# GpSimd takes the residuals of the exponents in blocks of 512 columns instead of 1024

### Which function is being tuned?

```python
qkv = tokens(_gn(x)) @ w_qkv.T                    # (B, 1024, 3 * 384)
q, k, v = qkv.reshape(B, N, 3, 8, 48).transpose(2, 0, 3, 1, 4)
attn = softmax(einsum('bhnd,bhmd->bhnm', q, k) * 48 ** -0.5)
out = einsum('bhnm,bhmd->bhnd', attn, v)
return x + from_tokens(out @ w_proj.T + b_proj)
```

### Which lines change?

GpSimd issues one instruction for each block of 512 columns, with a wait for that block's exponent, instead of one for two blocks with a wait for the second. The count in `lows_before` goes by blocks, and TensorE waits for the residual in every step instead of in every second step where GpSimd made it. Which engine makes which block stays as it was.

```diff
@@ lows_before
         if low_by_dve(g):
             return sum(low_by_dve(f) for f in range(g + 1))
-        return sum(not low_by_dve(f) for f in range(0, g + 1, 2))
+        return sum(not low_by_dve(f) for f in range(g + 1))
@@ values, TensorE
-                if low_by_dve(g) or g % 2 == 0:
-                    pe.wait_ge(plo_dve if low_by_dve(g) else plo_pool, lows_before(g))
+                pe.wait_ge(plo_dve if low_by_dve(g) else plo_pool, lows_before(g))
@@ GpSimd
-            for g in range(0, STEPS, 2):
+            for g in range(STEPS):
                 if not low_by_dve(g):
                     r = g % PRING
-                    pool.wait_ge(p_ready, g + 2)
-                    nc.gpsimd.tensor_tensor(p_lo[:, r:r + 2, :], p_f[:, r:r + 2, :], p_hi[:, r:r + 2, :], ALU.subtract)\
-                        .then_inc(plo_pool, 1)
+                    pool.wait_ge(p_ready, g + 1)
+                    nc.gpsimd.tensor_tensor(p_lo[:, r, :], p_f[:, r, :], p_hi[:, r, :], ALU.subtract).then_inc(plo_pool, 1)
```

### What does the profiler show before the change?

The page is one execution under the profiler, slowest core; times in us unless marked ns, Lnnn a source line. Parts: engine busy times, 40 slices in busy tenths (PEclk is TensorE's granted clock), DMA queues, the critical chain, the costliest instruction groups (busy, mean ns, idle before and its releaser), DMA issues. The chain is left out here.

```text
span 214.0 us, 4846 instructions; the slowest of 8 cores (212.5 to 214.0 us)
## 1 busy us (share of the span) xinstructions
PE 187.2 (88%) x1832; PEld 108.8 (51%) x1832; DVE 170.6 (80%) x365; ACT 144.6 (68%) x274; POOL 108.9 (51%) x66
## 2 busy tenths in 40 slices
PE   0076799899999999999999899998998988799993
PEld 0063243563566565646565556654554545467641
DVE  3579958768569856798989799899699989988653
ACT  2063655557588878877778789897987986759210
POOL 8808970003718366554555755957659554433000
PEclk9999589999999999999999999999999999999998
DMA  6990012400113340000013304000000000000025
GB/s 128 282 322 3 0 38 59 128 0 3 39 42 75 70 109 5 3 2 0 6 37 77 107 4 95 19 5 2 3 0 3 0 3 0 0 6 3 0 98 196
DMA packets 6303, 10.55 MB, mean 49 GB/s; under 512 B 1160, under 2 KB 2312, under 8 KB 6280
## 3 DMA queue, kind: packets, MB, share of 16 engines
q1 hardware_dynamic: 6280, 10.24, 17.9%
HBM read 3.93 MB, written 1.57 MB: 26 GB/s over the span
## 5 line engine op out<-in xcount | busy, mean ns | idle before, releaser
L948 POOL TENSOR_TENSOR p_lo<-p_f 128x1024 f16<-128x1024 f32 x43 | 85.8, 2001 | 79.0 <-ACT p_f L611 78.8
L611 ACT ACTIVATE p_f<-score_ps,score_scale 128x512 f32<-128x512 f32 x128 | 88.2, 698 | 28.3 <-PE score_ps L482 26.9
L762 DVE CUSTOM_DVE_ANT_0 pair_max<-sm_ps,excess 128x512 bf16<-128x512 f32 x64 | 43.8, 684 | 20.6 <-ACT excess L633 12.8
L496 PE MATMUL o_ps<-v_sb,p_f 128*128 128x97 f16 x512 | 52.4, 205 | 0.0
L481 PE MATMUL score_ps<-qx,kx 97*128 97x512 f16 x128 | 48.3, 378 | 2.2 <-DMA qx<-max_t 2.2
L498 PE MATMUL o_ps<-v_sb,p_lo 128*128 128x49 f16 x512 | 49.5, 184 | 0.0
L482 PE MATMUL score_ps<-qx,kx 96*128 96x512 f16 x128 | 48.6, 379 | 0.0
L496 PEld LDWEIGHTS o_ps<-v_sb,p_f 128*128 128x128 bf16 x512 | 41.7, 97 | 11.5
L776 DVE TENSOR_TENSOR p_lo<-p_f 128x512 f16<-128x512 f32 x42 | 45.8, 1098 | 0.0
L498 PEld LDWEIGHTS o_ps<-v_sb,p_lo 128*128 128x128 f16 x512 | 38.9, 96 | 11.4
L633 ACT ACTIVATE excess<-sm_ps 128x512 f32<-128x512 f32 x64 | 38.3, 599 | 6.5 <-PE sm_ps L464 6.5
(11 more groups left out here) (136 smaller groups left out, 251.7 us busy)
## 6 DMA issues: line engine op xcount, KB each, us to landing
kx<-qk SPq DMA_DIRECT2D x12, 192.0 KB, 3.3
p_f<-w_qkv_t SPq DMA_DIRECT2D x3, 576.0 KB, 9.3
x_res<-x SPq DMA_DIRECT2D x6, 256.0 KB, 5.5
out<-x_res SPq DMA_DIRECT2D x6, 256.0 KB, 2.1
qx<-qk SPq DMA_DIRECT2D x12, 96.0 KB, 2.3
wp_st<-w_proj_t SPq DMA_DIRECT2D x1, 576.0 KB, 10.6
kx<-qk SPq DMA_DIRECT2D x4, 128.0 KB, 2.4
qx<-qk SPq DMA_DIRECT2D x4, 64.0 KB, 2.0
```

The costliest lines, as they stand in the source:

```text
L496: nc.tensor.matmul(bank[:, q * VW:q * VW + 2 * D + 1], p_hi[:, r, c], v_sb[:, mt, u, 0:2 * D + 1], start=(mt == 0 and q == 0), stop=False, ...
L611: nc.scalar.activation(p_f[:, g % PRING, :], score_ps[g % RING][:], ACT.Exp, scale=score_scale[:, 0:1]).then_inc(p_ready, 1)
L762: nc.vector.tensor_tensor_reduce(pair_max[:, k % 2, :], sm_ps[1][:], excess[:, k % 2, :], 1.0, LEAST, ALU.add, ALU.max, max_row[:, n % 2, ...
L948: nc.gpsimd.tensor_tensor(p_lo[:, r:r + 2, :], p_f[:, r:r + 2, :], p_hi[:, r:r + 2, :], ALU.subtract)\
```

### How long did it take before?

| what | value |
|---|---|
| median of 3 runs | 216.41 us (215.9 to 218.01) |
| the profiled execution's own time | 215.45 us |
| its span, slowest of 8 cores | 214.0 us (212.5 to 214.0) |
| TensorE busy | 187.2 us, 88% |
| VectorE busy | 170.6 us, 80% |
| ScalarE busy | 144.6 us, 68% |
| GpSimd busy | 108.9 us, 51% |

### What was expected?

TensorE was taken to set the pace, with VectorE close behind; of 11.0 us of TensorE waits, half of the halved 5.5 us counted, other costs nothing: 216.4 - 2.8 = 213.6 us, range 210.5 to 217.3 us.

### Faster or slower?

New time over old: 0.9716, so faster.

The changed kernel took 210.46 us (median of 4 runs, 210.08 to 210.85), the kernel before 216.25 us beside it (4 runs): 5.8 us less. The ratio is 0.9716, with a 95% interval of 0.966 to 0.9773. The profiled execution's span fell from 214.0 to 209.4 us.

The account below looks back on a forecast made before the run.

Parts of the forecast that it names:

- VectorE stands still until the GpSimd instruction is over, and the remainder halves: VectorE's 42 residuals, stretched 17 us by GpSimd instructions: half-length instructions give back about 8.5 us of VectorE time.
- An earlier residual by itself is worth nothing, and 43 more waits on TensorE cost nothing: Values use a residual six steps after its exponent, so starting earlier gains nothing; 43 added TensorE waits put at nothing.
- GpSimd absorbs 43 more instructions: GpSimd's residuals fill 85.8 us with 79.0 us idle before them; that idle time was to absorb 43 more instructions.
- TensorE's waits of 11.0 us, halved, would give 5.5 us: TensorE's waits on VectorE: 6.9 + 1.7 us for row maxima, 2.4 us for their turn; halving gives 5.5 us.
- ScalarE's exponents and TensorE's own work lie close behind, so I take half of that, 2.8 us: Discount on the 5.5 us from TensorE's halved waits: other work close behind leaves a gain of 2.8 us.
- The strongest way to the slower side: 43 new GpSimd starts each stop VectorE some 0.07 us net: about 219.4 us; slower by over 1% had chance 0.14.

### Why was the prediction right in its direction and too small?

The main cause of the measured 5.8 us is that VectorE waits for the end of the one GpSimd instruction that is under way, and that instruction is now about half as long: at least 1.032 us for 512 columns instead of 1.889 us for 1024. With only the instruction cut in two, and every wait left as it was before, the kernel took 208.41 us against 215.79 us, a ratio of 0.9662; the whole change took 209.85 us beside it.

- **VectorE stands still until the GpSimd instruction is over, and the remainder halves.** Right in kind, and too small for the residuals. The prediction put 8.5 us of VectorE time on them; they gave 10.7 us (mean 1098 to 842 ns, where the least is 669 and 668 ns). Divisions, key differences and the scaling of the maxima were stretched less as well, and `o_lo` more (7.2 to 14.1 us); in all VectorE's busy time fell by 13.6 us.
- **An earlier residual by itself is worth nothing, and 43 more waits on TensorE cost nothing.** No gain from the start was seen, but the two together are not free: with the shorter instruction alone the kernel is 1.4 us faster than with the earlier start and the 43 waits as well. Which of the two costs it stays open, as no run has one without the other; with 256 columns an instruction, and both of them kept, the span is within 0.4 us of the kernel with the shorter instruction alone.
- **GpSimd absorbs 43 more instructions.** Right: its residuals take 100.0 us instead of 85.8 us, and it still idles for 58.9 us ahead of them.
- **TensorE's waits of 11.0 us, halved, would give 5.5 us.** Near the gain of 5.8 us, but in part by luck, as the base was incomplete. The waits it named fell by 4.3 us, to 6.7 us. It left out TensorE's 5.2 us of waits for the transfer of the row maxima, which hangs on the same VectorE results; these fell by 4.4 us. The two falls overlap in part, and the 1.4 us above stand against them.
- **"ScalarE's exponents and TensorE's own work lie close behind, so I take half of that, 2.8 us."** This is the step that failed. Neither lay that close behind: with GpSimd's residuals cut to 8 columns of each block and the rest of them left out, so that hardly any collision was left, the spans fell by 10.2 to 10.6 us, far more than the 5.8 us in question. Only there did TensorE's own work become the limit, busy for 140.0 of the 140 us from 60 to 200 us; in the kernel before it is busy for 133.1 us of them and in the changed one for 137.7 us. ScalarE shows it in the kernel before: it idled for 28.3 us ahead of its exponents, 26.9 us of it until TensorE's scores came, so it followed TensorE and did not limit it (the row is below). The discount had no row behind it, and no run shows that half of the waits brings nothing; without it the sum is 216.4 - 5.5 = 210.9 us. The measured 210.46 us lies just below the low end of the range, 210.5 us.
- **The strongest way to the slower side, a cost for each further meeting of the two engines.** It did not come. With 256 columns an instruction, 172 of them instead of 86, the span stayed 7.6 us under the kernel before's, level with the 512-column version that keeps the pair's waits (206.2 and 205.85 us).

The row of ScalarE's exponents in the kernel before (busy, mean ns | idle before, releaser):

```profile
L611 ACT ACTIVATE p_f<-score_ps,score_scale 128x512 f32<-128x512 f32 x128 | 88.2, 698 | 28.3 <-PE score_ps L482 26.9
```

### What carries over to other kernels?

When two engines share something that is held for a whole instruction, the length of the other engine's instruction is a latency of yours: compare the least and the mean duration of one kind of instruction, and where they differ, look up what the other engine was doing when the long ones ended. Then shorten the holder's instructions until its fixed cost per instruction (here some 175 ns, an estimate: two of 512 columns take at least 2 x 1032 ns and one of 1024 takes 1889 ns) eats what the shorter stalls give. Change the length by itself and leave the waits alone: 512 columns with the kernel before's waits took the span 7.9 us down, as much as 256 columns with the earlier start and the finer counting, 7.6 us, and 512 columns with those gave only 5.5 us. And count everything that the limiting engine waits for and that hangs on the stalled one, transfers too, and discount it only by a limit that has a row of its own.

### What did the runs show of the hardware that was not expected?

A VectorE instruction of 4 columns, the scaling of the maxima (one SBUF tensor in, SBUF out), is caught too: 229 ns in the median, 1776 ns at most in the kernel before, 281 ns at most in the changed one, and 987 ns at most with 512-column instructions and the kernel before's waits. One of 1.13 us ended within 0.02 us of the GpSimd residual's end. The Trainium skill has `tensor_scalar` among the operations that can enter a two-port mode, where its operands allow one, and so contend ("SBUF — State Buffer", Who interferes with whom); these rows agree, for the shortest of operands.

GpSimd's residuals are stretched in return, though less: 1181 ns in the mean against 1032 ns at least in the changed kernel. And where the collisions fall matters, beside how long they are: in the changed kernel, 1.4 us slower than the one that only has the shorter instruction, they fall more on the `o_lo` ahead of the row maxima (879 against 499 ns) and less on VectorE's residuals (842 against 884 ns). That the start one exponent earlier is what moves them is not shown.
